# Cross-attention and mixture of experts: the routing weights of the experts spread through DRAM and multiplied on GpSimd

### What is the reference?

```python
# x: 64 x 64 tokens of 128 features; ctx likewise
x = x + attention(layernorm(x), ctx, ctx, mask)          # 16 heads of 64, causal
y = layernorm(x)
scores = sigmoid(y @ gate_w.T)                           # 16 experts
topk_w, topk_idx = top_k(scores, 2)
topk_w = topk_w / (topk_w.sum(-1, keepdims=True) + 1e-20) * 2.5
route = zeros((T, 16)).at[arange(T)[:, None], topk_idx].set(topk_w)
g, u = einsum('th,ehm->etm', y, w_gate), einsum('th,ehm->etm', y, w_up)    # 64 wide per expert
eo = einsum('etm,emh->eth', silu(g) * u, w_down)
shared = silu(y @ ws_gate) * (y @ ws_up) @ ws_down
x = x + einsum('te,eth->th', route, eo) + shared
```

### What was edited?

The matmul that spread the routing weights is gone. The transposed route (16 x 512) is stored to a DRAM scratch, and eight broadcast DMAs per quad read it back, each two rows over 128 partitions, into a ring. GpSimd multiplies SiLU's output by the ring (`scale`), and VectorE has one product per block instead of two, with no split of the route. The low halves of the hidden values go to GpSimd for even blocks and the shared one, to VectorE for odd blocks. The second norm runs on ScalarE as scale and bias. Norm, transposes and logits of a quad come at the end of the quad two before it (steps 5 to 8), its choice of experts in steps 0 to 3 of the quad before it, and its route at step 4. Around the first quad, the mask for spreading is no longer built, and norms, route and weight splits move into the last body of attention.

```diff
-        route2 = route_f.bitcast(F32R)
...
         flat3 = lambda ap: ap.rearrange("p n d -> p (n d)")
...
             sp.dma_start(wd_raw[:, 0:1024], w_down).then_inc(ffn_in, 16)
             sp.dma_start(wd_raw[0:MID, 1024:1152], ws_down).then_inc(ffn_in, 16)
-            with sp.Fori(0, QUADS) as quad:
+            def store_route(quad):
+                sp.wait_ge(route_copied, quad + 1)
+                sp.dma_start(routes[bass.ds(quad, 1)].rearrange("q e t -> (q e) t"), route_t).then_inc(route_stored, 16)
+                sp.wait_ge(route_stored, 16 * (quad + 1))
+            def load_spread(quad, n):
+                sp.dma_start(ring[:, n, :], routes[bass.ds(quad, 1), 2 * n:2 * n + 2, :].rearrange("q a t -> (q a) t")
+                             .unsqueeze(1).to_broadcast([2, MID, QT])).then_inc(spread_in[n], 16)
...
                 sp.dma_start(out[:, bass.ds(4 * quad, 4), :], out_sb).then_inc(out_stored, 16)
+            def quad_body(quad, first):
+                store_route(quad + 1)
+                for n in range(8):
+                    if n == 6 and not first:
+                        store_out(quad - 1)
+                    sp.wait_ge(scaled, 8 * quad + n + 1)
+                    load_spread(quad + 1, n)
+            sp.wait_ge(ffn_lo_made, 4)
+            store_route(0)
+            for n in range(8):
+                load_spread(0, n)
+            quad_body(0, True)
+            with sp.Fori(1, QUADS - 1) as quad:
+                quad_body(quad, False)
+            store_out(QUADS - 2)
+            store_out(QUADS - 1)
             sp.wait_ge(out_stored, 16 * QUADS)
...
             def x2_low(quad):
+                pool.wait_ge(x2_hi_made, quad + 1)
                 pool.wait_ge(x2_f_made, quad + 1)
                 nc.gpsimd.tensor_tensor(x2_lo[:, bass.ds(quad, 1), :].rearrange("p a t -> p (a t)"), x2_f,
                                         x2_hi[:, bass.ds(quad, 1), :].rearrange("p a t -> p (a t)"),
                                         ALU.subtract).then_inc(x2_lo_made, 1)
+            def scale(quad, n):
+                pool.wait_ge(spread_in[n], 16 * (quad + 1))
+                pool.wait_ge(silu_made, BLOCKS * quad + n + 1)
+                nc.gpsimd.tensor_tensor(sg[:, n % 3], sg[:, n % 3], ring[:, n, :], ALU.mult).then_inc(scaled, 1)
...
                 at = place(n)
                 nc.gpsimd.tensor_tensor(hid_lo[0:rows, at], hid[0:rows, at], hid_hi[0:rows, at],
-                                        ALU.subtract).then_inc(hid_lo_made, 1)
-            def quad_body(quad, first, last):
-                for n in range(BLOCKS - LAG if last else BLOCKS):
-                    hid_low(quad, n)
-                    if n == 1 and not last:
-                        x2_low(quad + 1)
+                                        ALU.subtract).then_inc(even_lo_made, 1)
+            def quad_body(quad, first, ahead):
+                for n in range(BLOCKS):
+                    if n < BLOCKS - 1:
+                        scale(quad, n)
+                    if n % 2 == 1:
+                        hid_low(quad, n - 1)
                     if n in (4, 5) and first:
                         deviation2(GROUPS - 6 + n)
-            weight_low(0)
-            weight_low(1)
+                    if n == BLOCKS - 1:
+                        hid_low(quad, n)
+                        if ahead:
+                            x2_low(quad + 2)
             x2_low(0)
...
                         project_keys(into, j0, key_bank[0])
                         pe.wait_ge(b_lo_made, 2) if start_up else pe.wait_ge(r_lo_made, 4 * pair - 1)
                         project_keys(into, j0 + 1, key_bank[1])
+                    if last and s == 2:
+                        logits(0, key_bank[0])
                     if last and s == 3:
                         pe.wait_ge(masked, 2 * PAIRS)
-                        turn_x2(0, score_bank[1])
+                        turn_x2(1, x2_bank, xn2)
                     if r == 0 and not first:
                         pe.wait_ge(masked, 2 * pair + 3)
                         turn_attn(group - 2, score_bank[0])
                             at_least(pe, attn_copied, group - 1)
                         add_heads(1 - parity, range(8 * r, 8 * r + 8))
-                    if last and s == 3:
-                        pe.wait_ge(x2_made, GROUPS - 2)
-                        logits(0, score_bank[0])
+                    if last and s == 1:
+                        pe.wait_ge(keys_copied, 8 * GROUPS)
+                        turn_x2(0, key_bank[0], xn2_first)
                     pe.wait_ge(pt_lo_made, 2 * pair + 2)
                     if r == 0:
...
+            def gate_up(quad, n, ahead=True):
                 hi = x2_hi[:, bass.ds(quad, 1), :].rearrange("p a t -> p (a t)")
                 lo = x2_lo[:, bass.ds(quad, 1), :].rearrange("p a t -> p (a t)")
-                q = n % 2
-                step_no = BLOCKS * quad + n
-                if n < BLOCKS - 1:
-                    at_least(pe, prod_made, step_no - 1 if n > 1 else step_no - 2)
-                if isinstance(quad, int) and quad == 0 and n == 0:
-                    pe.wait_ge(r_lo_made, 4 * PAIRS - 3)
                 if n == BLOCKS - 1:
-                    at_least(pe, hid_made, 8 * quad + n - 1)
-                    three(spread_bank[q][:], wg_hi[:, n, :], wg_lo[:, n, :], hi, lo).then_inc(gate_done, 1)
+                    if ahead:
+                        pe.wait_ge(route_copied, quad + 2)
+                    three(route_bank[:], wg_hi[:, n, :], wg_lo[:, n, :], hi, lo).then_inc(gate_done, 1)
                     return
+                q, bank_free = n % 2, BLOCKS * quad + (n - 1 if n >= 2 else n - 2)
+                if n == 0:
+                    pe.wait_ge(x2_lo_made, quad + 1)
+                at_least(pe, silu_made, bank_free if n != 1 else BLOCKS * quad - 1)
                 three(gate_bank[q][:], wg_hi[:, n, :], wg_lo[:, n, :], hi, lo).then_inc(gate_done, 1)
-                at_least(pe, hid_made, 8 * quad + n - 1)
-                three(up_bank[q][:], wu_hi[:, n, :], wu_lo[:, n, :], hi, lo)
...
-            def quad_body(quad, first, last):
+            def turn_y(quad):
+                pe.wait_ge(y_copied, quad + 1)
+                at_least(pe, out_made, quad)
+                for k in range(4):
+                    ins = nc.tensor.transpose(y_bank[:, k * P:(k + 1) * P], y_t[:, k * P:(k + 1) * P], ident[:])
+                ins.then_inc(y_turned, 1)
+            def quad_body(quad, first, ahead):
                 for n in range(BLOCKS):
-                    if n == 0:
-                        pe.wait_ge(x2_lo_made, quad + 1)
+                    gate_up(quad, n, ahead > 0)
+                    if first and n == 0:
+                        pe.wait_ge(r_lo_made, 4 * PAIRS)
+                        pe.wait_ge(attn_copied, GROUPS - 1)
+                        pe.wait_ge(x2_made, GROUPS - 1)
+                        add_heads(1, range(HEADS))
+                        logits(1, x2_bank)
                     if first and n == 1:
-                        spread(quad, n)
-                        continue_first(quad)
-                        continue
-                    up(quad, n)
-                    if first and n == 0:
...
-                    elif n == 0:
-                        turn_route(quad, misc)
-                    elif n < BLOCKS - 1:
-                        spread(quad, n)
+                        pe.wait_ge(x2_made, GROUPS - 1)
+                        turn_attn(GROUPS - 1, acc[:, GT:2 * GT])
                     if n >= LAG:
                         down(quad, n - LAG)
                     elif not first:
                         down(quad - 1, BLOCKS - LAG + n)
-                    if n == 0:
-                        spread(quad, n)
-                    if n == 1 and not last:
-                        turn_x2(quad + 1, misc)
-                    if n == 2 and not last:
-                        logits(quad + 1, misc)
+                    if n == 4 and ahead >= 1:
+                        turn_route(quad + 1, route_bank)
                     if n == 5 and not first:
-                        turn_y(quad - 1, last)
...
+            def layer_norm2(quad, into):
+                act.wait_ge(rstd2_made, 2 * quad + 2)
+                if not isinstance(quad, int) or quad >= 2:
+                    act.wait_ge(x2t_done, quad)
+                for k in range(4):
+                    last = nc.scalar.activation(into[:, k, :],
+                                                xall[:, bass.ds(4 * quad + k, 1), :].rearrange("p a d -> p (a d)"),
+                                                ACT.Identity,
+                                                bias=shift2[:, bass.ds(4 * quad + k, 1), :].rearrange("p a b -> p (a b)"),
+                                                scale=rstd2[:, bass.ds(4 * quad + k, 1), :].rearrange("p a b -> p (a b)"))
+                last.then_inc(xn2_made, 1)
```

(215 more changed lines are left out.)

113 lines of the change are left out of this document (53 added, 60 removed).

### What does the profiler show before the change?

The page is one execution under the profiler, slowest core; times in us unless marked ns, Lnnn a source line. Parts: engine busy times, 40 slices in busy tenths (PEclk is TensorE's granted clock), DMA queues, the critical chain, the costliest instruction groups (busy, mean ns, idle before and its releaser), DMA issues.

```text
span 562.2 us, 11167 instructions
## 1 busy us (share of the span) xinstructions
PE 526.7 (94%) x3388; PEld 418.2 (74%) x3388; DVE 457.6 (81%) x1118; ACT 327.1 (58%) x599; POOL 318.7 (57%) x314
## 2 busy tenths in 40 slices
PE   6989999999999999999999984798999999999996
PEld 3848788787787887887877853786878777787774
DVE  5499788988988988988988988679797797977865
ACT  2666666666666666756756644634645546455463
POOL 2456756756747647647656645545645556455551
PEclk8999999999999999999999998899999999999999
DMA  8051011011011001001100300000000000000001
GB/s 260 3 160 38 2 38 39 2 37 37 0 37 37 9 28 37 22 16 37 36 1 28 119 2 0 1 1 1 1 19 0 19 19 0 19 0 19 19 1 38
DMA packets 10502, 16.62 MB, mean 30 GB/s; under 512 B 1714, under 2 KB 5874, under 8 KB 10354
## 3 DMA queue, kind: packets, MB, share of 16 engines
q1 hardware_dynamic: 9840, 15.05, 8.5%
q10 hardware_dynamic: 642, 1.32, 0.7%
HBM read 14.27 MB, written 2.10 MB: 29 GB/s over the span
## 4 chain that ended last, share of the span: by engine, by line
PE 69%; DVE 16%; issue 7%; POOL 4%; ACT 2%; DMA 1%; DVEq 1%; ACTq 0%; POOLq 0%
PE bank L437 14%; PE bank L439 14%; PE bank L438 14%; PE bank L478 9%; PE bank L498 8%; PE bank L487 5%; DVE keys L1203 4%; PE bank L690 2%; DVE picked L1180 1%; PE bank L536 1%; PE bank L528 1%; DVE craw L1215 1%; DVE marked L1175 1%; DVE r_lo L937 1%; DMA keys<-in_mask 1%
## 5 line engine op out<-in xcount | busy, mean ns | idle before, releaser
L411 POOL TENSOR_TENSOR r_lo<-keys,r_hi 128x512 fp32r<-128x512 f32 (+1 forms) x69 | 89.4, 1300 | 84.2 <-ACT r_hi L766 84.2
L341 POOL TENSOR_TENSOR probs<-probs,inv 128x512 f32<-128x512 f32 x62 | 64.5, 1061 | 81.2 <-DVE inv L1024 81.2
L766 ACT ACTIVATE r_hi<-bank 128x512 fp32r<-128x512 f32 (+1 forms) x136 | 70.9, 603 | 63.9 <-PE bank L498 54.2
L937 DVE TENSOR_TENSOR r_lo<-bank,r_hi 128x512 fp32r<-128x512 f32 x128 | 79.5, 683 | 31.2 <-ACT r_hi L766 31.2
L333 POOL TENSOR_TENSOR probs<-probs,row_max 128x512 f32<-128x512 f32 x62 | 64.8, 1046 | 44.7 <-DVE row_max L1005 44.7
L437 PE MATMUL bank<-ct_hi,m_hi 128*128 128x256 f32 x256 | 76.8, 300 | 0.7 <-POOL ct_lo L314 0.7
L766 ACT ACTIVATE keys<-bank 128x512 f32<-128x512 f32 x128 | 72.7, 591 | 7.7 <-PE bank L439 6.0
L438 PE MATMUL bank<-ct_hi,m_lo 128*128 128x256 f32 x256 | 72.9, 285 | 0.0
L437 PE MATMUL bank<-r_hi,b_hi 128*128 128x256 f32 x256 | 72.9, 285 | 0.0
L439 PE MATMUL bank<-ct_lo,m_hi 128*128 128x256 f32 x256 | 72.9, 285 | 0.0
L438 PE MATMUL bank<-r_hi,b_lo 128*128 128x256 f32 x256 | 72.6, 283 | 0.0
(11 more groups left out here) (139 smaller groups left out, 1288.2 us busy)
## 6 DMA issues: line engine op xcount, KB each, us to landing
craw<-in_ctx SPq DMA_DIRECT2D x32, 128.0 KB, 2.8
ctr<-in_ctx_t SPq DMA_DIRECT2D x16, 128.0 KB, 2.4
xt<-in_x_t SPq DMA_DIRECT2D x16, 128.0 KB, 2.5
out_x<-craw SPq DMA_DIRECT2D x8, 256.0 KB, 2.0
xall<-in_x SPq DMA_DIRECT2D x1, 1536.0 KB, 6.9
keys<-in_w_gate SPq DMA_DIRECT2D x1, 576.0 KB, 3.5
keys<-in_wk ACTq DMA_DIRECT2D x2, 256.0 KB, 4.4
keys<-in_wq SPq DMA_DIRECT2D x2, 256.0 KB, 4.1
```

The source lines that it names most:

```text
L341: nc.gpsimd.tensor_tensor(part, part, inv[:, 8 * half:8 * half + 8].unsqueeze(2).to_broadcast([P, 8, SEQ]), ALU.mult).then_inc(probs_made, 1)
L411: nc.gpsimd.tensor_tensor(hid_lo[0:rows, at], hid[0:rows, at], hid_hi[0:rows, at], ALU.subtract).then_inc(hid_lo_made, 1)
L766: copy = lambda dst, src: nc.scalar.activation(dst, src, ACT.Copy)
L937: sub = lambda dst, a, b: nc.vector.tensor_tensor(dst, a, b, ALU.subtract)
```

### How long did it take before?

| what | us |
|---|---|
| median of three runs (lowest, highest) | 564.32 (563.77, 564.62) |
| profiled execution, its time | 564.1 |
| profiled execution, its span | 562.2 |
| busy in the span: TensorE / VectorE / ScalarE / GpSimd | 526.7 / 457.6 / 327.1 / 318.7 |
| busy in a stretch of 19 us of the quads (487 to 506): TensorE / VectorE / ScalarE / GpSimd | 18.24 / 15.06 / 10.84 / 10.78 |
| TensorE busy in 340 to 350, of 10 us, and granted clock | 4.07, 0.87 |
| `add_experts` starts in the second, fifth and eighth quads | 410.70, 481.19, 548.69 |
| mean of a SiLU / of a copy to the high half, 128x512, ScalarE | 0.595 / 0.629 |
| mean of the GpSimd product at line 341, 128x512 with a broadcast operand | 1.061 |

### What happened to the run time?

Run time went up by 29.9%.

The changed kernel takes 733.3 us (732.7 to 734.6, four runs) against 564.5 in the same comparison: a ratio of 1.299, interval 1.297 to 1.300. That is 168.8 us slower, outside the forecast range of 552 to 575. The profiled execution has a span of 732.9 us.

The account below looks back on a forecast made before the run. TensorE was taken to set the pace in the quads: 20.0 + 2.1 + 1.8 + 0.7 gave a period of about 24.6 us against 23.5. The total was 564.3 + 6.5 - 5 = 565.8 us, range 552 to 575.

Parts of the forecast that it names:

- VectorE's chain: The route's chain, packed into steps 0 to 3 on VectorE, delivers the route some 12.3 us into the quad.
- GpSimd's products: In each quad GpSimd gets eight products besides its low halves, 14 x 1.30 = 18.2 us.
- The matmuls taken out: Eight matmuls fewer on TensorE in each quad save 8 x 0.23 = 1.8 us, 14.5 us in all.
- The forecast's floor: A quad's time on TensorE without the new waits falls to about 20 us, from a period of 23.5.
- The two waits: In each quad TensorE waits about 2.1 us for the route and 1.8 for the logits, behind two ScalarE copies.
- The collisions: VectorE's operations on SBUF alone stall against GpSimd in the quads, adding 0.7 us to the period.
- The boundary: Around the first gate matmul and first quad, waits for GpSimd and routing shrink, a gain taken as 5 us.

Follow-up runs that it names:

- wide loads: The changed kernel with each spread load cut in two DMAs, one route row over 64 partitions each, 64 as the slowest dimension: 594.4 us, ratio 1.052.

### Why was the prediction wrong?

**Where the 168.8 us went.** The spread loads are the main cause. With each load cut in two so that 64 partitions were its slowest dimension, the kernel took 594.4 us, 138.9 less; with the same two loads written as 2 x 32 it took 742.0, and as 4 x 16 it took 598.4. The change writes each load as 2 x 64 x 512, and the profile shows a DMA share of 0.13, which is two of 16 engines (2/16 = 0.125), at 51 GB/s, 5.1 us for 256 KB. Eight are 41 us, and a quad takes 44.4 instead of 23.5. GpSimd's product by the ring is the second cause: with wide loads and that product cut to 8 of its 512 columns the kernel took 565.9 us, another 28.4 less. The Trainium skill, "DMA: Bandwidth & Descriptors", section "Why a DMA increments its semaphore by 16 and not by 1", gives a rule: the number of engines is the largest k up to 16 that divides the slowest dimension (other than 1) of both sides. The runs agree for 2 and 4, with shares of 0.13 and 0.27. By the same rule 64 would give 16 engines; the trace has 172 GB/s and a share of 0.52 there, at a rate at which SyncE's issues, 0.63 us apart, allow 208, so it does not count the engines.

**The step that failed.** The forecast's sum had no term for the loads at all. It listed matmuls, VectorE's chain, GpSimd's products and two waits, and took for granted that the ring would be full in time; no case in it had the loads on the path. No row of before stood for such a load: no DMA there is a broadcast, and the 256 KB output store lands in 2.0 us:

```profile
out_x<-craw SPq DMA_DIRECT2D x8, 256.0 KB, 2.0
```

An estimate from that store, 8 x 2.0 = 16 us per quad, would have stayed hidden too; the loads took 5.1 us each, two and a half times as much. So the term that was put at nothing is 41 us of loads in a quad that was to take 24.6.

**The matmuls taken out: right, but not worth their sum.** The forecast gave 1.8 us per quad. With wide loads and GpSimd's product cut to 8 columns a quad takes 24.5 us, more than the 23.5 before, though it has eight matmuls fewer: TensorE waits 2.5 us there, and its clock is 0.94. The forecast's floor, the 20.0 us that a quad was to take without waits, was also low: 23.5 less before's own wait of 1.1 and less 1.8 is 20.5, and what is left with wide loads beside waits and clock is some 21.

**The two waits: right in kind, the size of the route's in part by luck.** The forecast had 2.1 us for the route, which VectorE's packed chain delivers late, and 1.8 for the logits, behind ScalarE's copies. With wide loads five quads have 2.5 and 1.6 in the mean. But the forecast had the chain start 2.9 us after the quad's first matmul, deliver at 12.3 and be wanted at 10.2. In one quad of that kernel, first matmul at 454.64, VectorE's first product started 6.0 us in, and the route was turned at 15.4 and wanted at 12.8: each came some 3 us late, and the difference hid it. With GpSimd's product cut to 8 columns the wait for the route was 0.9, so most of it hangs on GpSimd's product.

**The collisions and the queue of GpSimd: mis-sized.** The forecast had 0.7 us per quad, and a period of 24.6; with wide loads it is 28.65. Two things are missing in it. The first is GpSimd's order: at a quad's start the low half of the shared expert and of the norm stand ahead of the first product, so VectorE's first product comes late and an up matmul waits, 1.1 us in the mean of five quads and 1.73 in this one. This is how the timeline of that kernel shows it:

```profile
454.64 0.47 PE L472 MATMUL bank<-r_hi,wg_hi 128*128 x1
...
456.89 1.28 POOL L443 TENSOR_TENSOR r_lo<-keys,r_hi 64x512 fp32r<-64x512 f32 x1 [4.33 <-ACT r_hi L775]
...
458.13 1.29 POOL L430 TENSOR_TENSOR r_lo<-ctr,r_hi 128x512 f32 x1
459.38 2.49 POOL L437 TENSOR_TENSOR keys<-keys 128x512 f32<-128x512 f32 x2
460.68 0.69 DVE L1221 TENSOR_TENSOR keys<-bank,keys 128x512 f32<-128x512 f32 x1 [7.25 <-POOL keys L437]
```

The second is the clock: the five quads of before, with one wait of 1.1 us each, had a granted clock of 1.00; with wide loads TensorE waits 5.3 us per quad, stretches behind some of the waits have matmuls 0.43 us apart instead of 0.23, and the mean clock of 0.92 costs about 2.3 us per quad. Of the 4.05 us by which the period was missed, the clock is 2.3, the up matmul 1.1, the floor 1.1 and the route 0.4, less the 0.7 for collisions and 0.2 at the logits. With GpSimd's product cut to 8 columns the period was 24.5.

Collisions between VectorE and GpSimd are real and part of the wait. With wide loads VectorE's low halves, both inputs in SBUF, take 0.853 us in the mean; in the changed kernel, where GpSimd idles 60% of the time, the same ones take 0.684, and with the product cut, 0.683. The choice of experts takes 1.147 with wide loads and 0.195 in the other two. It is not the DMAs: with the route loaded for the first quad alone, and GpSimd as busy, the same two operations take 0.855 and 1.146. The Trainium skill, "GPSIMD Engine Reference", section "1. Specifications", says that GpSimd shares its SBUF interfaces with VectorE, with contention from VectorE's instructions in a two-port mode or with two SBUF inputs; the trace agrees.

**The boundary: wrong.** The forecast gave back 5 us. With wide loads the first gate matmul comes at 360.88 against 362.81, 1.9 us earlier: the wait of 3.12 us ahead of it is gone, but TensorE's longest wait in the last body of attention grew from 5.96 to 7.54 us. The first quad then loses the gain. Its three waits of before, 2.8 us together, became one of 1.05 and one of 4.88, the latter for the route of the next quad.

**What stays open.** The split of the 28.4 us between GpSimd's queue order, the collisions and the clock was not taken apart by a run. The control with 2 x 32 is 8.7 us slower than the change, which has half as many loads; its quads take 45.8 us in place of 44.6, and why was not tried. How many engines a load with 64 as its slowest dimension uses was not counted.

### What carries over to other kernels?

Count the engines before the bytes: a DMA whose slowest dimension is a broadcast pair ran on two of them here (51 GB/s), and the profile told it by a flat DMA share (0.13) with waits on the queue. Write it so that the partitions are slowest, by one DMA per row if need be, even at twice the number of DMAs. And before work is moved to GpSimd from an engine that is the bottleneck, put the new operation into the chain of one block and into GpSimd's in-order queue; 1.3 us there cost 28.4 us in all, twice the 14.5 that the forecast had for the matmuls taken out.

### What did the runs show of the hardware?

- Rate against the slowest dimension, 2 KB rows from DRAM to SBUF: 2 gives 51 GB/s (share 0.13), 4 gives 103 (0.27), 64 gives 172 over its first 9.4 us (0.52), near the 208 at which SyncE issued them.
- A small store behind queued loads waits for them: the 32 KB route store took 13.1 us in the median behind the 2 x 64 loads, and 1.6 with wide ones.
- Sixty-four reads of one 2 KB row were no obstacle at these rates.
- TensorE's granted clock over five quads was 1.00 before, with waits of 1.1 us per quad, 0.92 with 5.3 us, and 0.81 with a period of 44.6 us; matmuls behind a wait of 2.6 us were 0.43 us apart instead of 0.23.
- A VectorE subtraction of 128x512 with both inputs in SBUF took 0.684 us beside a GpSimd that idles 60% of the time and 0.853 beside one that is busy 64%; a 128x64 operation went from 0.195 to 1.147.
